# Four score banks, narrower attended products and new instruction orders in an eight-core attention and mixture-of-experts layer

### What does this kernel compute?

```python
def reference(x, ctx_512, g_xattn, g_ffn, ...):
    ...
    # attention: q from x (256 wide), k and v from ctx_512 (128 wide), all with biases
    scores = jnp.einsum('bhqd,bhkd->bhqk', qh, kh) * scale
    attn = jax.nn.softmax(scores, axis=-1)
    out = jnp.einsum('bhqk,bhkd->bhqd', attn, vh)
    return concat @ Wo + bo
    ...
    # feed-forward: shared expert plus coefficients times every expert
    router_probs = jax.nn.softmax(jnp.einsum('bsh,he->bse', x, router), axis=-1)
    topk_probs, topk_idx = jax.lax.top_k(router_probs, TOP_K)
    ...
    gate = jnp.einsum('th,ehd->etd', x_flat, experts_gate)
    up = jnp.einsum('th,ehd->etd', x_flat, experts_up)
    expert_out = jnp.einsum('etd,edh->eth', jax.nn.silu(gate) * up, experts_down)
    routed = jnp.einsum('eth,te->th', expert_out, coef)
    ...
    x = x + jnp.tanh(g_xattn[0]) * attention(layernorm(x), ctx_512)
    x = x + jnp.tanh(g_ffn[0]) * feed_forward(layernorm(x))
```

### What does the change do?

- The first 12 score steps (all 8 of batch element 0, and 4 of element 1) rotate through four banks, the two of `ps_s` and the two of `ps_gu`; each waits for the exponentials of the last step in the same bank. Later ones keep the two banks. The first gate and up chunk waits for these 12 steps, and the product of the value bias goes to `ps_d`.
- For batch elements 0 and 1 the third piece of the turned probabilities goes to `ps_d` in place of `ps_b`, so that `ps_b` need be free of its first piece alone. The first down product waits for the copies of these pieces.
- An attended product of a block of keys goes over the columns of those heads alone that have keys in the block (2, 3, 2, 3 and 2 of 8 heads, 17 columns each) and no longer over all 136 columns. Only these parts of `vbd` are set to zero, in 5 calls.
- 70 products of zeros stand at the start of TensorE's list in place of 42.
- All four lists have a new order. TensorE turns the first `x` before the first keys; ScalarE takes the values and the high part of the router weights before the keys; GpSimd computes the first inverse deviation before it zeroes `vbd`.

```diff
+HEADS_IN = [range(i * P // LK, -(-min((i + 1) * P, GW) // LK)) for i in range(NB)]
...
+N_FOUR = 12
...
-        def p_bank(c):
-            return ps_c if c == 1 else ps_b
+        def p_bank(b, c):
+            return ps_c if c == 1 else ps_d if c == 2 and b < 2 else ps_b
+
+        def s_slot(b, s):
+            return s % 4 if NSTEP * b + s < N_FOUR else s % 2
+
+        def s_bank(b, s):
+            n = s_slot(b, s)
+            return (ps_gu if n // 2 else ps_s)[:, n % 2]
+
+        def s_before(b, s):
+
+            same = [n for n in range(NSTEP * b + s) if s_slot(*divmod(n, NSTEP)) == s_slot(b, s)]
+            return divmod(same[-1], NSTEP) if same else None
...
-                sp.wait_ge(w_vzero, 1)
+                sp.wait_ge(w_vzero, NB)
...
-                pe.wait_ge(a_klo, 3)
                 for m in range(KD):
-                    last = mm(ps_gu[:, 0, 0:D], bv_rows[:, m], wo[:, m], start=(m == 0), stop=(m == KD - 1))
+                    last = mm(ps_d[:, 0:D], bv_rows[:, m], wo[:, m], start=(m == 0), stop=(m == KD - 1))
...
-                if b > 0 or s > 1:
-                    pe.wait_ge(a_exp, NSTEP * b + s - 1)
+                if s_before(b, s):
+                    before, step = s_before(b, s)
+                    pe.wait_ge(a_exp, NSTEP * before + step + 1)
                 for n in range(2):
-                    last = mm(ps_s[:, s % 2, 0:HALF], qs[:, g, t * P:(t + 1) * P], kbd[:, n, g], start=(n == 0), stop=(n == 1))
...
                 if c == 2:
-                    pe.wait_ge(a_pT[0], TPB * b + t + 1)
+                    if b < 2:
+                        pe.wait_ge(*((a_pT[2], TPB * b + t) if b or t else (w_bsum, 1)))
+                    else:
+                        pe.wait_ge(a_pT[0], TPB * b + t + 1)
                 elif c == 1 and t == 1:
                     pe.wait_ge(a_on, TPB * b + 1)
                 elif c == 0 and t == 1:
-                    pe.wait_ge(a_pT[2], TPB * b + 1)
+                    pe.wait_ge(a_pT[0 if b < 2 else 2], TPB * b + 1)
...
-                    last = nc.tensor.transpose(p_bank(c)[0:rows, n * P:(n + 1) * P],
+                    last = nc.tensor.transpose(p_bank(b, c)[0:rows, n * P:(n + 1) * P],
...
-                        last = mm(ps_c[:, m * VW:(m + 1) * VW], pT[0:rows, t, at], vbd[0:rows, i, :, m, b],
-                                  start=(i == 0), stop=(i == NB - 1))
+                        j, n = HEADS_IN[i][0], len(HEADS_IN[i])
+                        last = mm(ps_c[:, m * VW + j * VC:m * VW + (j + n) * VC], pT[0:rows, t, at],
+                                  vbd[0:rows, i, j:j + n, m, b], start=(i == 0), stop=(i == NB - 1),
+                                  skip_group_check=True)
...
-                pe.wait_ge(a_pT[2], TPB * (b + 1))
+                pe.wait_ge(a_pT[0 if b < 2 else 2], TPB * (b + 1))
...
-                        pe.wait_ge(w_bsum, 1)
+                        pe.wait_ge(a_exp, N_FOUR)
...
+                if n_ch == 0:
+                    pe.wait_ge(a_pT[2], TPB * 2)
...
-            keep_warm(42); keys(0); keys(1); keys(2); turn_x(0); values(0); values(1); queries(0); keys(3)
-            scores(0, 0); scores(0, 1); bias_through_wo(); scores(0, 2); scores(0, 3); turn_p(0, 0, 0); turn_x(1)
-            scores(0, 4); turn_p(0, 0, 1); scores(0, 5); turn_p(0, 0, 2); queries(1); scores(0, 6); scores(0, 7)
-            attend(0, 0); scores(1, 0); turn_p(0, 1, 0); turn_p(0, 1, 1); turn_p(0, 1, 2); scores(1, 1)
-            attend(0, 1); scores(1, 2); turn_o(0); scores(1, 3); out_proj(0); scores(1, 4); turn_p(1, 0, 0)
...
+            keep_warm(70); turn_x(0); keys(0); values(0); values(1); queries(0); keys(1); keys(2); keys(3)
+            scores(0, 0); scores(0, 1); bias_through_wo(); turn_x(1); scores(0, 2); scores(0, 3); scores(0, 4)
+            turn_p(0, 0, 0); queries(1); turn_p(0, 0, 1); scores(0, 5); turn_p(0, 0, 2); scores(0, 6); scores(0, 7)
+            attend(0, 0); turn_p(0, 1, 0); scores(1, 0); turn_p(0, 1, 1); turn_p(0, 1, 2); scores(1, 1); attend(0, 1)
+            scores(1, 2); turn_o(0); scores(1, 3); scores(1, 4); out_proj(0); scores(1, 5); turn_p(1, 0, 0)
+            turn_p(1, 0, 1); turn_p(1, 0, 2); scores(1, 6); attend(1, 0); turn_x2(0); turn_p(1, 1, 0); scores(1, 7)
+            route(0); gate_up(0, 0); gate_up(0, 1); turn_coefs(0); turn_p(1, 1, 1); gate_up(0, 2); turn_x(2)
...
-            norm(0); keys_hi(0); keys_hi(1); keys_hi(2); values_out(0); values_out(1); queries_hi(0, 0)
-            gains_tanh(); queries_hi(0, 1); wr_hi(); keys_hi(3); queries_hi(0, 2); queries_hi(0, 3); exps(0, 0)
...
+            norm(0); values_out(0); wr_hi(); values_out(1); gains_tanh(); keys_hi(0); queries_hi(0, 0)
+            queries_hi(0, 1); keys_hi(1); queries_hi(0, 2); keys_hi(2); queries_hi(0, 3); keys_hi(3); norm(1)
+            exps(0, 0); exps(0, 1); exps(0, 2); exps(0, 3); probs_out(0, 0); bias_gained_out(); exps(0, 4)
+            queries_hi(1, 0); exps(0, 5); exps(0, 6); exps(0, 7); queries_hi(1, 1); queries_hi(1, 2); probs_out(0, 1)
...
-                G.memset(vbd[:].rearrange("p i j m b c -> p (i j m b c)"), 0.0).then_inc(w_vzero, 1)
+                for i, heads in enumerate(HEADS_IN):
+                    G.memset(vbd[:, i, heads[0]:heads[-1] + 1].rearrange("p j m b c -> p (j m b c)"), 0.0
+                             ).then_inc(w_vzero, 1)
...
-            values_zero(); inv_std1(0); keys_spread(0, 0); keys_spread(0, 1); inv_std1(1); keys_spread(0, 2)
-            keys_spread(0, 3); keys_spread(1, 0); keys_spread(1, 1); keys_spread(1, 2); biased(0); inv_std1(2)
...
+            inv_std1(0); values_zero(); wr_lo(); inv_std1(1); keys_spread(0, 0); keys_spread(0, 1); keys_spread(0, 2)
+            keys_spread(0, 3); biased(0); keys_spread(1, 0); keys_spread(1, 1); keys_spread(1, 2); keys_spread(1, 3)
+            weights_lo(1); inv_std1(2); keys_spread(2, 0); keys_spread(2, 1); inv_std2(0); keys_spread(2, 2)
...
```

More of the change, by code:

```diff
@@ L361, in scores @@
                     pe.wait_ge(a_kbd, QG * b + g + 1)
-                if b > 0 or s > 1:
-                    pe.wait_ge(a_exp, NSTEP * b + s - 1)
+                if s_before(b, s):
+                    before, step = s_before(b, s)
+                    pe.wait_ge(a_exp, NSTEP * before + step + 1)
                 for n in range(2):
-                    last = mm(ps_s[:, s % 2, 0:HALF], qs[:, g, t * P:(t + 1) * P], kbd[:, n, g], start=(n == 0), stop=(n == 1))
+                    last = mm(s_bank(b, s)[:, 0:HALF], qs[:, g, t * P:(t + 1) * P], kbd[:, n, g], start=(n == 0), stop=(n == 1))
                 last.then_inc(a_s, 1)
@@ L503, in _ @@
[L503 to L522, removed]
@@ new lines, in _ @@
+            scores(1, 2); turn_o(0); scores(1, 3); scores(1, 4); out_proj(0); scores(1, 5); turn_p(1, 0, 0)
+            turn_p(1, 0, 1); turn_p(1, 0, 2); scores(1, 6); attend(1, 0); turn_x2(0); turn_p(1, 1, 0); scores(1, 7)
+            route(0); gate_up(0, 0); gate_up(0, 1); turn_coefs(0); turn_p(1, 1, 1); gate_up(0, 2); turn_x(2)
+            turn_p(1, 1, 2); gate_up(0, 3); queries(2); gate_up(0, 4); scores(2, 0); down(0, 0); attend(1, 1)
+            scores(2, 1); gate_up(0, 5); scores(2, 2); down(0, 1); turn_o(1); gate_up(0, 6); out_proj(1); scores(2, 3)
@@ new lines, in _ @@
+            down(0, 2); scores(2, 4); gate_up(0, 7); turn_p(2, 0, 0); gate_up(0, 8); turn_p(2, 0, 1); down(0, 3)
+            turn_x2(1); scores(2, 5); down(0, 4); gate_up(0, 9); turn_p(2, 0, 2); scores(2, 6); down(0, 5); route(1)
+            scores(2, 7); gate_up(1, 0); attend(2, 0); turn_coefs(1); turn_p(2, 1, 0); down(0, 6); turn_x(3)
+            gate_up(1, 1); turn_p(2, 1, 1); queries(3); gate_up(1, 2); turn_p(2, 1, 2); scores(3, 0); down(0, 7)
+            down(0, 8); scores(3, 1); down(0, 9); gate_up(1, 3); gate_up(1, 4); attend(2, 1); down(1, 0); down(1, 1)
@@ new lines, in _ @@
+            turn_o(2); scores(3, 2); gate_up(1, 5); down(1, 2); scores(3, 3); down(1, 3); gate_up(1, 6); out_proj(2)
+            scores(3, 4); gate_up(1, 7); gate_up(1, 8); scores(3, 5); down(1, 4); scores(3, 6); down(1, 5)
+            turn_p(3, 0, 0); turn_p(3, 0, 1); turn_x2(2); gate_up(1, 9); turn_p(3, 0, 2); gate_up(2, 0); route(2)
+            turn_p(3, 1, 0); attend(3, 0); down(1, 6); scores(3, 7); down(1, 7); gate_up(2, 1); turn_p(3, 1, 1)
+            down(1, 8); turn_coefs(2); turn_p(3, 1, 2); down(1, 9); gate_up(2, 2); attend(3, 1); gate_up(2, 3)
@@ new lines, in _ @@
+            turn_o(3); gate_up(2, 4); out_proj(3); down(2, 0); down(2, 1); gate_up(2, 5); down(2, 2); gate_up(2, 6)
+            turn_x2(3); down(2, 3); gate_up(2, 7); route(3); gate_up(2, 8); down(2, 4); gate_up(2, 9); turn_coefs(3)
+            down(2, 5); down(2, 6); gate_up(3, 0); down(2, 7); gate_up(3, 1); gate_up(3, 2); down(2, 8); down(2, 9)
+            gate_up(3, 3); gate_up(3, 4); down(3, 0); gate_up(3, 5); gate_up(3, 6); down(3, 1); gate_up(3, 7)
```

(86 more changed lines are left out.)

48 lines of the change are left out of this document (removed).

### What did one profiled run look like?

One profiled execution on the slowest core, in us unless ns is written; L12 is line 12 of the kernel. 1 busy time (PEld: TensorE's weight loads), 2 busy tenths in 40 slices (PEclk: granted clock), 3 DMA queues, 4 the chain that ended last, 5 costly groups with the idle time before them and its releaser, 6 DMA issues.

```text
span 175.6 us, 3693 instructions; the slowest of 8 cores (172.0 to 175.6 us)
## 1 busy us (share of the span) xinstructions
PE 163.1 (93%) x1238; PEld 153.6 (87%) x1238; DVE 97.0 (55%) x298; ACT 99.9 (57%) x298; POOL 110.8 (63%) x142
## 2 busy tenths in 40 slices
PE   7598788877999999999999999999999999999993
PEld 7466478756898998999999999999999999999993
DVE  2044868958559288258458527266646462364342
ACT  2235999998936397686565674943317425333440
POOL 8528254999994239997760984343617857688550
PEclk9999999999999999999999999999999999999999
DMA  5996117800000240000250100000061100710001
GB/s 91 252 296 232 40 33 231 301 36 0 0 4 0 49 196 2 6 2 0 32 213 0 60 0 4 2 0 4 2 241 30 33 0 2 243 52 7 4 0 60
DMA packets 6109, 12.11 MB, mean 69 GB/s; under 512 B 709, under 2 KB 3916, under 8 KB 5580
## 3 DMA queue, kind: packets, MB, share of 16 engines
q1 hardware_dynamic: 6092, 11.89, 21.5%
...
## 4 chain that ended last, share of the span: by engine, by line
PE 71%; ACT 8%; DMA 8%; DVE 7%; issue 3%; SPq 1%; POOL 0%; DVEq 0%; ACTq 0%; POOLq 0%
PE ps_gu L466 30%; PE ps_d L490 13%; PE ps_c L397 7%; ACT pr L585 4%; DMA ffn_whole<-coef_scratch 4%; PE ps_c L416 3%; DMA wk<-in_wk 3%; PE ps_s L365 3%; PE ps_c L384 2%; PE ps_a L336 2%; PE ps_s L490 2%; PE ps_b L384 2%; ACT qs L575 1%; PE ps_s L344 1%; DVE wg L858 1%
## 5 line engine op out<-in xcount | busy, mean ns | idle before, releaser
L972 POOL TENSOR_TENSOR h<-hf,h 128x256 fp32r<-128x256 f32 x38 | 27.8, 736 | 15.3 <-ACT h L638 15.0
L466 PE MATMUL ps_gu<-x2T,wg 128*128 128x256 f32 x240 | 36.5, 287 | 0.3 <-issue 0.3
L466 PE MATMUL ps_gu<-x2T,wu 128*128 128x256 f32 x240 | 35.3, 282 | 0.0
L585 ACT ACTIVATE pr<-ps_s,mx 128x77 f32<-128x77 f32 x128 | 30.8, 338 | 6.9 <-DVE mx L737 6.5
L466 PEld LDWEIGHTS ps_gu<-x2T,wg 128*128 128x128 f32 x240 | 31.4, 189 | 0.6 <-issue 0.5
L466 PEld LDWEIGHTS ps_gu<-x2T,wu 128*128 128x128 f32 x240 | 31.6, 188 | 0.0
L490 PE MATMUL ps_d<-wd,h 128*128 128x256 f32 x210 | 31.5, 286 | 0.0
L967 POOL TENSOR_TENSOR hf<-hf,ffn_whole 128x256 f32<-128x256 f32 x32 | 23.3, 736 | 9.4 <-DVE hf L838 6.4
L623 ACT ACTIVATE ffn_whole<-ps_gu 128x256 f32<-128x256 f32 x31 | 11.9, 385 | 29.6 <-PE ps_gu L466 29.6
L490 PEld LDWEIGHTS ps_d<-wd,h 128*128 128x128 f32 x210 | 27.6, 189 | 0.1
L950 POOL TENSOR_TENSOR kbd<-kt,consts 128x616 fp32r<-128x616 f32 x16 | 19.5, 1221 | 11.4 <-DVE kt L721 7.3
...
## 6 DMA issues: line engine op xcount, KB each, us to landing
...
```

The source lines that it names most:

```text
L466: last = mm(ps_gu[:, n_ch % 2, at:at + S], w2[:, w, k, c * P:(c + 1) * P], x2T[:, b % 2, a, k], start=(n == 0), stop=(n == 3 * KD - 1))
L585: last = nc.scalar.activation(pr[:, t, m, at:at + LK], ps_s[:, s % 2, j * LK:(j + 1) * LK], ACT.Exp, bias=mx[:, s, j:j + 1])
L972: G.tensor_tensor(h2[:, n_ch % HBUF, 1], hf[:, n_ch % HBUF], f32(h2[:, n_ch % HBUF, 0]), ALU.subtract).then_inc(f_hlo, 1)
```

### How fast was the old version?

| What | Value |
|---|---|
| time, median of 3 runs (lowest to highest) | 177.66 us (177.54 to 177.72) |
| span of the profiled execution, slowest core | 175.6 us (cores 172.0 to 175.6) |
| TensorE busy in that span | 163.1 us (93%) |
| GpSimd busy | 110.8 us (63%) |
| ScalarE busy | 99.9 us (57%) |
| VectorE busy | 97.0 us (55%) |
| TensorE busy from 70 to 170 us (sum over the trace's stages) | 100.0 of 100 us |
| TensorE idle from 20 to 70 us (the same) | 5.4 us |
| first `x` normalised by ScalarE, ready to be turned | 7.93 us |
| TensorE's part of the chain that ended last | 71% |
| granted TensorE clock, mean of the cores | 0.99 to 1.00 of full |

### What was predicted before the run?

TensorE was taken to bound the kernel from 70 to 170 us, and chains through ScalarE, VectorE and GpSimd before that. Gains of 2.2 + 2.0 + 0.7 = 4.9 us off 177.66 gave 172.8 us, range 169.8 to 176.3.

### What happened to the run time?

New time over old: 1.051, so slower.

The changed kernel takes 185.29 to 186.78 us, against 177.6 us for the kernel before (median of the runs beside it): a ratio of 1.051, with a 95% interval of 1.045 to 1.057, so about 9 us slower. The forecast was 172.8 us.

The account below looks back on a forecast made before the run.

Parts of the forecast that it names:

- the narrowing: Attended products over 34 or 51 of 136 columns: each of 160 passes loses 4 to 5 ns, 0.7 us in all.
- The start: First x turned before the keys, some 2.5 us sooner; first scores 2.2 us sooner; 70 zeros end near 8.7 us.
- The middle: From 20 to 70 us, four banks and the separate third piece win back 2.0 of TensorE's 5.4 us idle.
- The slower case that the prediction named: Later keys and GpSimd's full list delay weights' low parts and first feed-forward chunks some 3 us: 178.5 us; slower, chance 0.10.

Follow-up runs that it names:

- run 236: Not a run label: the count of instructions, without the zeros, that TensorE had run by 50 us with both causes taken back; 223 in the kernel before.

### Why the prediction of a faster kernel was wrong

The forecast was 172.8 us, 4.9 us less than the 177.66 us before; measured were 185.3 to 186.8 us, a ratio of 1.051 (1.045 to 1.057). The sum had three gains and no price for what the new orders put side by side, nor for the clock. Point by point:

**The main cause: a block of VectorE by GpSimd, 5.5 to 6.1 us with the low clock behind it.** The prediction put nothing in its sum for what one engine's operation does to another's beside it. The new lists bring the first routing coefficients, small VectorE operations, beside two GpSimd operations of 2.90 and 2.87 us on the low parts of the weights. The two VectorE operations, 0.18 and 0.76 us before, then last 2.74 and 2.80 us; TensorE's next call needs the coefficients and stands for 5.96 us (6.0 us on five of the eight cores, 2.6 to 4.1 us on the others), and VectorE's next calls stand in the same queue. With nothing but the two GpSimd operations moved behind one other call, the VectorE operations took 0.17 us each, TensorE waited 0.75 us, and the kernel took 180.6 to 182.4 us, a ratio of 1.024 to the kernel before; the mean span of the cores fell from 182.8 to 177.3 us. With TensorE's and VectorE's calls reordered instead, the time stayed at 187.4 us: on the slowest core another pair of two-operand VectorE operations was then held for 5.64 us. The Trainium skill, in "SBUF — State Buffer", section "SBUF: two separate sides", says that VectorE instructions with two SBUF inputs and GpSimd instructions that read SBUF lock a shared pair of ports against each other for the whole instruction. The traces agree: the ends of the two held operations (52.55 and 55.39 us) follow the ends of GpSimd's (52.52 and 55.36 us) by 0.03 us. In the kernel before, the first of the two ran in a gap of GpSimd, which it met by its order; the prediction read that GpSimd was full at 5.00 of 5 us, but took this for a matter of GpSimd's own lateness and not of what else it would hold up.

**The second cause: narrower products, 2.3 us slower alone and 2.4 to 3.0 us by the mean span of the cores in the changed kernel.** The prediction took the narrowing as 0.7 us less work. As work this was about right or somewhat small: at the full clock the last result of a group of 20 passes comes after 2.31 us instead of 2.49, and the next instruction starts 0.09 to 0.18 us sooner, in 8 groups 0.7 to 1.4 us. But on most cores the granted clock falls behind these groups, to half. With the narrowing alone put into the kernel before, the kernel took 180.0 us, a ratio of 1.013 (1.007 to 1.019); the clock was at 0.61 and 0.50 from 30 to 40 us on a core that had 1.00 there before, and the second group took 4.48 us. With the wide products back in the changed kernel, the clock was 1.00 from 30 to 50 us, and the mean span of the cores was 180.4 us instead of 182.8. This step failed in its sign: the prediction priced passes at the full clock and had no term for the clock itself, which was 0.99 to 1.00 in the kernel before and did not stay so with the new mix of passes.

**The stall also costs clock.** After the stand of 5.96 us TensorE runs at a clock of 0.50 from 55 to 60 us; with GpSimd's two operations moved and the stall gone, the clock is 1.00 there on all eight cores. In the slow stretch a chunk of 12 passes took 2.56 us instead of 1.44. The Trainium skill, "TensorE: Matmul & The Clock Gate", section "Part 1: The HAM clock gate", has the clock go between a half and a full rate by how busy the engine has been; the stages read here are at 0.50 or 1.00, or at a mean of the two, which agrees with two levels (1.2 and 2.4 GHz); the clock of 0.50 behind the stand of 5.96 us agrees as well. Behind the narrow products in the kernel before, the busy time gave no such sign: TensorE was busy for all of the 5 us up to 30 us, stood for 0.97 us, and then ran at half the clock.

**The start: 2.2 us predicted, 0.8 us found over the cores.** The prediction said that turning the first `x` ahead of the keys brings the first scores 2.2 us sooner, and that the 70 zeros end near 8.7 us. Between the slowest cores of the two kernels the scores came 2.6 us sooner (14.76 us instead of 17.36), and the zeros ended at 7.92 us. But the mean over all eight cores is 14.9 instead of 15.7 us. In the kernel before, the slowest core and in part five others ran their first keys at half the rate (0.72 us a pass instead of 0.42). On the two cores with full rate the first scores began at 14.22 and 14.58 us, and in the changed kernel, where TensorE waits 0.9 to 1.3 us for the keys that GpSimd spreads, at 14.70 and 15.15 us. So the new order itself gained nothing there, and what the other cores gained points to the clock at the first keys; this was not tested alone. The term was read from the slowest core, whose start was the latest of the eight.

**The middle: 2.0 us from four banks and new orders, not found at the end.** With both causes taken back, which leaves the start, the banks and the orders, the kernel took 176.7 and 177.5 us, against 177.4: no gain, where the prediction had 4.2 us for these parts. A gain is there early and is given back. Without the zeros, TensorE had run 236 instructions by 50 us as the mean of the cores, 223 in the kernel before; by 100 us it was 620 to 619, by 150 us 1025 to 1030. So the step that carried a gain from before 70 us whole to the end failed as well: a TensorE that ran ahead waited again later. One of these waits can be read. The kernel before had no idle time in TensorE from 70 us on; now it waited 1.20 us at 82.69 us for the second batch element's coefficients. Three VectorE operations before it lasted 0.59, 0.65 and 1.08 us and ended 0.03 to 0.04 us after GpSimd operations: the main cause again, in a smaller form. From 60 to 70 us TensorE was idle for 0.56 us, 0.22 in the kernel before, and on three cores the clock was at 0.66 to 0.76 from 15 to 20 us. How much each of these gives back was not separated.

**The slower case that the prediction named**, 178.5 us, had GpSimd's full list in it, but delayed weights as the way; the measured way was another, and it left out the clock.
